# Part of the first pair of the second attention moved into the last pairs of the low-rank stage

## The chip, the cores and the metric

The kernel runs on one core of one Trainium2 chip. It is written with one instruction stream per engine (TensorE, VectorE, ScalarE, GpSimd and the DMA queue of SyncE; in the profile PE, DVE, ACT, POOL and SP), and the streams meet at semaphores only. The metric is the time of one execution on the device in microseconds; the kernel before has a median of 566.26 us over 3 runs (565.19 to 566.5).

## The reference

A batch of 16 x 64 rows of 512 numbers passes through two layers. Each of the four steps adds its result to x:

```
x = x + L0_xattn(layernorm(x), ctx, ...)     # attention over channels
x = x + L0_ffn(layernorm(x), A, B, Wr, br)   # low rank, routed
x = x + L1_xattn(layernorm(x), ctx, ctx, w_q, w_k, w_v, w_out, mask)
x = x + L1_ffn(layernorm(x), ...)            # 16 experts, top 2, and a shared one

def L0_ffn(x, A, B, Wr, br):
    scores = H * softmax(x @ Wr.T + br)
    low = einsum('bsd,hrd->bshr', x, A)
    return 2.0 * einsum('bshr,hor,bsh->bso', low, B, scores)

def L1_xattn(q, k, v, w_q, w_k, w_v, w_out, mask):
    query, key, value = q @ w_q.T, k @ w_k.T, v @ w_v.T   # 32 heads of 16 for queries, 8 groups for keys, values
    attention = softmax(where(mask, query . key / 4, min))
    return (attention . value) @ w_out.T
```

Keys and values of the second attention come from ctx alone; only its queries need the x that the low-rank step leaves.

## The kernel before

The 1024 rows stand in X as 8 tiles of 128 rows (two batch entries each, "pairs" in the code; PAIRS is 8). Each step is a loop over the pairs on every engine. `run_pairs` writes out pair 0, runs pairs 1 to 6 as a loop of three turns with two pairs each, and writes out pair 7. `run_pairs_a` writes out pair 0, loops over pairs 1 to 4 in two turns, and writes out pairs 5, 6 and 7. There is no planner: within each engine the order is the order in which the functions are called, and every wait is a count on a semaphore.

The low-rank stage (names ending in `_b`). For a pair, DVE makes the layer norm XN (L764), TensorE turns it into a bank (`rows_b`, L1326), ACT copies it to XNT (L601), TensorE multiplies it with `lora_in` (`low_rank`, L1333). DVE and ACT make the weights from the logits (`softmax_b`: L906, L908, L910, L914; the exponential is L606), TensorE turns them (L1348), ACT copies them (L611), TensorE makes the result (`result_b`, L1340), and DVE adds it to X (`residual_b`, L920) and takes the row statistics (L782). `aggregate` (L787, DVE) and `make_rstd` (L387, L389, POOL) turn the statistics of four tiles at a time into the factors of the next layer norm. The turned rows alternate between banks 0 and 1, the low-rank products between 2 and 3, the results between 5 and 7; bank 4 holds the turned weights.

The second attention (names ending in `_c`). Ahead of its own loop over the pairs it handles pair 0 alone. POOL copies the context to CT (`ctx_rows_c`, L463). TensorE makes keys and values of the pair into bank 6 (`keys_values_c`, L1379 and L1383); ACT copies the keys to KTh and the values, in four pieces, to Vbd (L625, L631); DVE makes KTl, the low part of the keys, from bank 6 and KTh (`keys_low`, L953); POOL multiplies KTh and KTl with a mask into the block-diagonal Kbd (`keys_c`, L479, four instructions on the tiles XNTh and XNTl). In the meantime DVE makes XN of the pair (`normalised_c`, L764), TensorE turns it into bank 4 (`rows_c`, L1371), ACT copies it to XNT (L620), and TensorE makes the queries into bank 5 (`queries_c`, L1394). ACT and DVE split these into Qh and Ql (L636, L959, both on the tiles SXh and SXl), and then come the scores (L1219 to L1221 and L1407), the softmax (L969, L973, L642), turning (L1415) and the values (L1429).

Before the change, TensorE finishes all eight low-rank pairs and the last result product, and then issues keys and values, `rows_c` and the queries of pair 0 of the second attention. ACT and DVE have the same order: first everything of the low-rank loop, then `keys_values_c` (ACT) or `keys_low` (DVE), then the rest. On DVE `residual_b` of pair 7 comes after `normalised_c`; on POOL both `make_rstd` of the phase stand ahead of `keys_c`. The matmuls here are fp32, and the profile shows two instructions for each of `low_rank`, `result_b`, keys, values and queries.

SP's queue fetches nothing in this stretch. The context (`ctx_t`) and the weights of the second attention are loaded long before it.

Of the kernel before, what the change touches and what calls it, by code (L numbers as in the profile page):

```python
# [51 lines left out]
def build(nc, io):  # L52
    with ExitStack() as ctx:
# [196 lines left out]
        ZEROED = 12  # L250
        WEIGHED = 25
# [130 lines left out]
        def _(gp):  # L382
# [83 lines left out]
            ctx_rows_c(None, 0)  # L466
            make_rstd(2, 0)
            make_rstd(2, 1)
# [16 lines left out]
            ctx_rows_c(None, 1)  # L485
# [47 lines left out]
        def _(act):  # L533
# [69 lines left out]
            def pair_b(base, p):  # L603
                u = p % 2
                act.wait_ge(b_mx, count(base, p, 1, 1))
                act.activation(lexp[:, u, :], logits[:, u, :], ACT.Exp, bias=lmax[:, u:u + 1],  # L606
                               accum_out=lsum[:, u:u + 1]).then_inc(b_exp, 1)
                if p + 1 < PAIRS:
                    rows_b(base, p + 1)
                act.wait_ge(b_lwt, count(base, p, 1, 1))  # L610
                act.activation(low_wT[:, u, :], bank(4)[:, 0:P], ACT.Copy).then_inc(b_lwT, 1)  # L611

            rows_b(None, 0)
            run_pairs(act, pair_b)

            act.wait_ge(constants_set, 6)

            def rows_c(base, p):
                act.wait_ge(c_tr, count(base, p, 1, 1))
                act.activation(XNT[:, p % 2].rearrange("p h t -> p (h t)"), bank(4), ACT.Copy).then_inc(c_xnt, 1)  # L620

            def keys_values_c(base, p):
                u = p % 2
                act.wait_ge(c_kv, count(base, p, 1, 1))
                act.activation(KTh[:, u, :], bank(6)[:, 0:P], ACT.Copy).then_inc(c_k, 1)  # L625
                if p >= 2:
                    act.wait_ge(c_pv, count(base, p, UNITS, -UNITS))
                v4 = bank(6)[:, P:2 * P].rearrange("p (a g d) -> p a g d", a=4, g=2)
                for b in range(2):
                    for g2 in range(2):  # L630
                        act.activation(Vbd[half[g2], u, b, :, DH * g2:DH * g2 + DH], v4[half[b], :, g2, :],  # L631
                                       ACT.Copy).then_inc(c_v, 1)

# [37 lines left out]
            keys_values_c(None, 0)  # L671
            rows_c(None, 0)
# [89 lines left out]
        def _(dve):  # L762
# [161 lines left out]
            def pair_b(base, p):  # L924
                if p + 1 < PAIRS:
                    if p == 1:
                        rstd_ready(1, 1)
                    normalised_b(base, p + 1)
                softmax_b(base, p)
                if p:  # L930
                    residual_b(base, p - 1)

            rstd_ready(1, 0)
            normalised_b(None, 0)
            residual(None, PAIRS - 1)
            statistics(PAIRS - 1, a_x, PAIRS)
            aggregate(1, 1)

            run_pairs(dve, pair_b)
            aggregate(2, 0)  # L940


# [5 lines left out]
            def keys_low(base, p):  # L948
                dve.wait_ge(c_k, count(base, p, 1, 1))
                dve.wait_ge(c_v, count(base, p, 4, 4))  # L950
                if p >= 2:
                    dve.wait_ge(c_kbd, count(base, p, 4, -4))
                dve.tensor_tensor(KTl[:, p % 2, :], bank(6)[:, 0:P], KTh[:, p % 2, :].bitcast(F32),  # L953
                                  op=ALU.subtract).then_inc(c_kl, 1)

# [61 lines left out]
            keys_low(None, 0)  # L1017
            rstd_ready(2, 0)
            normalised_c(None, 0)
# [193 lines left out]
        def _(pe):  # L1213
# [128 lines left out]
            def pair_b(base, p):  # L1342
                if p:
                    result_b(base, p - 1)
                if p + 1 < PAIRS:
                    rows_b(base, p + 1)
                pe.wait_ge(b_lw, count(base, p, 1, 1))
                pe.transpose(bank(4)[:, 0:P], low_w[:, p % 2, :], ident[:, :]).then_inc(b_lwt, 1)  # L1348
                if p + 1 < PAIRS:
                    low_rank(base, p + 1)  # L1350

            rows_b(None, 0)
            low_rank(None, 0)
            run_pairs(pe, pair_b)
            result_b(None, PAIRS - 1)

            pe.wait_ge(ld_wc, 80)  # L1360
            pe.wait_ge(ld_ctxt, 16)
            pe.wait_ge(constants_set, 6)

            def rows_c(base, p):


                if p:
                    pe.wait_ge(c_sub, count(base, p, UNITS, 2 - UNITS))
                pe.wait_ge(c_xn, count(base, p, 1, 1))
                for h in range(HC):  # L1370
                    last = pe.transpose(bank(4)[:, h * P:(h + 1) * P], XN[:, p % 2, h * P:(h + 1) * P], ident[:, :])  # L1371
                last.then_inc(c_tr, 1)
# [14 lines left out]
            def queries_c(base, p):  # L1387
# [8 lines left out]
                last.then_inc(c_qps, 1)  # L1396

# [244 lines left out]
```

## Time and profile before

| | |
|---|---|
| time, median of 3 | 566.26 us (565.19 to 566.5) |
| profiled execution | 566.99 us |
| span from the first to the last instruction | 565.1 us |
| mean granted TensorE clock | 0.954 |
| PE, weight load | 475.7 us busy (84%), 374.4 us (66%) |
| DVE, ACT, POOL | 381.0 us (67%), 253.5 us (45%), 256.2 us (45%) |
| chain that ended last, by engine | PE 42%, issue 19%, DVE 16%, POOL 10%, ACT 8%, DMA 3% |

The profile is of one execution. Busy time is the time in which at least one instruction of an engine runs; matmuls are pipelined, so their printed ends overlap the next one's start. The chain that ended last is followed back from the last instruction, at each step to what released it. The low-rank stage runs from about 154 to 183 us of the span, the second attention from there to about 340 us.

### The profile page before, as it was taken

The page shows a single profiled execution, that of the slowest core. Times are in us where ns is not written, and L with a number is a line of the kernel's source. Part 1 is how long each engine was busy: PE and PEld are TensorE (multiplying, and loading weights), DVE is VectorE, ACT ScalarE, POOL GpSimd, SP SyncE. Part 2 cuts the span into 40 slices and gives each one's busy share as a digit, 9 for nine tenths or more (in the row PEclk, how much of TensorE's full clock was granted, in tenths as well). Part 3 has the DMA queues.
Part 4 walks back from the last instruction along what each step waited for, and adds up shares of the span by engine and source line. Part 5 has one row for each costly group of instructions (what it writes and reads, how often), then busy time and mean ns, then how long its engine had stood idle before and what let it go on. Part 6 is the DMA issues. An engine that isn't in the chain of part 4 may idle for free.

```text
span 565.1 us, 10667 instructions
## 1 busy us (share of the span) xinstructions
PE 475.7 (84%) x3494; PEld 374.4 (66%) x3494; DVE 381.0 (67%) x777; ACT 253.5 (45%) x538; POOL 256.2 (45%) x227
## 2 busy tenths in 40 slices
PE   0688999999878689999999967999688888888993
PEld 0456766666645578888888647778566666666872
DVE  4667777677587357977778846764377777777367
ACT  0456665565633155443444413312266676665210
POOL 3365464645560461133321204337376666666460
PEclk9799999999999899999999976699799999999997
DMA  5930000004940000000000000025889999995373
GB/s 174 342 127 2 2 0 0 1 2 164 406 175 0 0 1 2 2 0 0 0 0 0 1 0 2 0 89 222 289 307 376 361 363 355 363 354 196 108 219 139
DMA packets 32078, 72.64 MB, mean 129 GB/s; under 512 B 4913, under 2 KB 5425, under 8 KB 31665
## 3 DMA queue, kind: packets, MB, share of 16 engines
q1 hardware_dynamic: 23984, 55.64, 26.9%
q0 software_dynamic: 2560, 8.39, 4.5%
q10 hardware_dynamic: 5504, 8.23, 3.9%
q8 instruction: 17, 0.28, 0.2%
q14 instruction: 13, 0.10, 0.0%
HBM read 49.44 MB, written 22.81 MB: 128 GB/s over the span
## 4 chain that ended last, share of the span: by engine, by line
PE 42%; issue 19%; DVE 16%; POOL 10%; ACT 8%; DMA 3%; SPq 1%; DVEq 0%; ACTq 0%; POOLq 0%
PE banks L1219 6%; PE banks L1394 5%; PE banks L1221 5%; PE banks L1220 5%; POOL PT L442 4%; DVE Wh L1160 3%; ACT SXh L718 3%; PE banks L1429 3%; POOL Pb L440 3%; POOL xs L509 3%; PE banks L1415 2%; PE banks L1564 2%; DVE Vs L1181 2%; DMA X<-in_x 2%; DVE Vs L1177 2%
## 5 line engine op out<-in xcount | busy, mean ns | idle before, releaser
L440 POOL TENSOR_TENSOR Pb<-Pb,rsums 128x512 f32<-128x512 f32 x32 | 34.9, 1090 | 57.4 <-DVE rsums L846 57.4
L1219 PE MATMUL banks<-Wh,SXh 128*128 128x256 f32 (+1 forms) x156 | 51.7, 332 | 6.7 <-DVE SXl L1099 6.1
L516 POOL TENSOR_TENSOR Wl<-Pb,Wh 128x1024 fp32r<-128x1024 f32 x17 | 40.6, 2390 | 25.0 <-ACT Wh L714 25.0
L479 POOL TENSOR_TENSOR XNTh<-KTh,block_mask 128x512 fp32r<-128x512 f32 x16 | 16.7, 1045 | 76.7 <-DVE KTl L953 76.7
L841 DVE TENSOR_REDUCE neg_max<-banks 128x1 f32<-128x512 f32 x64 | 41.0, 684 | 13.9 <-PE banks L1257 13.9
L1220 PE MATMUL banks<-Wl,SXh 128*128 128x256 f32 (+1 forms) x156 | 48.7, 312 | 0.0
L1221 PE MATMUL banks<-Wh,SXl 128*128 128x256 f32 (+1 forms) x156 | 48.5, 311 | 0.0
L516 POOL TENSOR_TENSOR Wl<-PT,Wh 128x1024 fp32r<-128x1024 f32 x16 | 38.6, 2412 | 20.8 <-ACT Wh L714 20.8
L648 ACT ACTIVATE PT<-banks 128x512 f32<-128x512 f32 x32 | 19.1, 598 | 55.2 <-PE banks L1415 55.2
L564 ACT ACTIVATE Pb<-banks,neg_max 128x512 f32<-128x512 f32 x32 | 22.0, 689 | 41.2 <-DVE neg_max L841 41.2
L1219 PEld LDWEIGHTS banks<-Wh,SXh 128*128 128x128 f32 x156 | 30.5, 196 | 11.2 <-DVE SXl L1099 7.0
L1283 PE MATMUL banks<-PT,Vs 128*64 128x128 f32 x512 | 34.8, 279 | 0.0
L442 POOL TENSOR_TENSOR PT<-PT,rsums 128x512 f32<-128x512 f32 x32 | 33.5, 1046 | 0.0
L981 DVE RECIPROCAL crec<-banks 128x128 f32<-128x128 f32 x32 | 30.4, 949 | 3.2 <-PE banks L1429 3.2
L1283 PEld LDWEIGHTS banks<-PT,Vs 128*64 128x64 f32 x512 | 27.3, 136 | 7.8 <-issue 7.0
L1394 PEld LDWEIGHTS banks<-XNT,w1q 128*128 128x128 f32 x256 | 31.2, 200 | 1.6 <-DVE X L920 1.0
L1394 PE MATMUL banks<-XNT,w1q 128*128 128x128 f32 x256 | 31.4, 283 | 0.8 <-ACT XNT L620 0.8
L1220 PEld LDWEIGHTS banks<-Wl,SXh 128*128 128x128 f32 x156 | 30.6, 196 | 1.5
L1221 PEld LDWEIGHTS banks<-Wh,SXl 128*128 128x128 f32 x156 | 30.5, 195 | 1.7
L387 POOL TENSOR_SCALAR var_eps<-mean_var 128x4 f32<-128x4 f32 x8 | 2.1, 257 | 62.0 <-DVE mean_var L787 62.0
L852 DVE COPY PT<-banks 128x512 f32<-128x512 f32 x32 | 21.9, 685 | 10.0 <-PE banks L1269 9.8
L1564 PE MATMUL banks<-ident,Vs 128*128 128x128 f32 x31 | 10.3, 333 | 20.5 <-DVE Vs L1181 20.5
(217 smaller groups left out, 1364.5 us busy)
## 6 DMA issues: line engine op xcount, KB each, us to landing
Pb<-in_w_all SPq DMA_DIRECT2D x17, 512.0 KB, 5.5
xs<-zeros SPq DMA_DIRECT2D x8, 1024.0 KB, 13.9
PT<-in_w_all SPq DMA_DIRECT2D x16, 512.0 KB, 5.5
ys<-CTX ACTq DMA_DIRECT2D x31, 256.0 KB, 5.2
Pb<-in_w_all SPq DMA_DIRECT2D x17, 256.0 KB, 4.2
Pb<-xs SPq DMA_DIRECT2D x16, 256.0 KB, 5.5
PT<-in_w_all SPq DMA_DIRECT2D x16, 256.0 KB, 4.4
PT<-xs SPq DMA_DIRECT2D x15, 256.0 KB, 5.6
```

The lines of the kernel that those rows point to most:

```text
L440: gp.tensor_tensor(p_rows(n, 0), p_rows(n, 0), rsums[:, 2 * n:2 * n + 1].broadcast_to([P, D]), op=ALU.mult).then_inc(a_norm, 1)
L442: gp.tensor_tensor(p_rows(n, 1), p_rows(n, 1), rsums[:, 2 * n + 1:2 * n + 2].broadcast_to([P, D]), op=ALU.mult).then_inc(a_norm, 1)
L516: gp.tensor_tensor(Wl[:, v, 0:W_GU], raw_gu(s % RAW), Wh[:, v, 0:W_GU].bitcast(F32), op=ALU.subtract).then_inc(r_wlg, 1)
L564: act.activation(p_rows(n, b), bank(s_bank), ACT.Exp, bias=neg_max[:, s_bank:s_bank + 1], accum_out=sums[:, 2 * n + b:2 * n + b + 1]).then ...
L841: dve.tensor_reduce(neg_max[:, s_bank:s_bank + 1], bank(s_bank), AX.X, ALU.max, negate=True).then_inc(a_max, 1)
L852: dve.tensor_copy(PT[:, n % 2, 0, :], bank(4)).then_inc(a_ptD, 1)
L981: dve.reciprocal(crec[:, j % 2, :], total).then_inc(c_rec, 1)
L1219: pe.matmul(out, lhs_h, rhs_h, start=first, stop=False)
L1220: pe.matmul(out, lhs_h, rhs_l, start=False, stop=False)
L1221: return pe.matmul(out, lhs_l, rhs_h, start=False, stop=final)
L1283: last = pe.matmul(bank(PV)[half[b], n * P:(n + 1) * P], Vs[:, p % 2, sc, half[b]], PT[:, n % 2, b, sc * P:(sc + 1) * P], start=(sc == 0), ...
L1394: last = pe.matmul(by_head[:, :, hd, :], w1q[:, h, hd, :], XNT[:, p % 2, h, :], start=(h == 0), stop=(h == HC - 1))
```

## The change

The keys and values of pair 0 are issued on TensorE at the end of the low-rank pair 5, and their copies on ACT and their low part on DVE at the end of pair 6. The first half's statistics are aggregated at the end of pair 5. The layer norm of the second attention's pair 0 is made on DVE after the softmax of pair 7 and before the residual of pair 6. TensorE turns it, now into bank 0, ahead of the result product of pair 7, and issues the queries once the residual of pair 6 (the last reader of bank 5) is done; the wait for the last residual stands ahead of the scores. The low-rank loop takes `run_pairs_a`'s form. On POOL the second `ctx_rows_c` moves ahead of the first `make_rstd` of the phase, and the second `make_rstd` behind the first `keys_c`. The functions themselves are unchanged but for the bank of `rows_c`; moved definitions are left out here.

```diff
 # GpSimd
             ctx_rows_c(None, 0)
+            ctx_rows_c(None, 1)
             make_rstd(2, 0)
-            make_rstd(2, 1)
...
             keys_c(None, 0)
-            ctx_rows_c(None, 1)
+            make_rstd(2, 1)
             gp.wait_ge(c_wh, 1)
 # ScalarE
             def rows_c(base, p):
                 act.wait_ge(c_tr, count(base, p, 1, 1))
-                act.activation(XNT[:, p % 2].rearrange("p h t -> p (h t)"), bank(4), ACT.Copy).then_inc(c_xnt, 1)
+                rows = bank(0 if base is None and p == 0 else 4)
+                act.activation(XNT[:, p % 2].rearrange("p h t -> p (h t)"), rows, ACT.Copy).then_inc(c_xnt, 1)
...
                 act.activation(low_wT[:, u, :], bank(4)[:, 0:P], ACT.Copy).then_inc(b_lwT, 1)
+                if p == PAIRS - 2:
+                    act.wait_ge(constants_set, CONSTANTS)
+                    keys_values_c(None, 0)
 
             rows_b(None, 0)
-            run_pairs(act, pair_b)
-
-            act.wait_ge(constants_set, 6)
+            run_pairs_a(act, pair_b)
+            act.wait_ge(b_low, PAIRS - 1)
+            rows_c(None, 0)
...
-            keys_values_c(None, 0)
-            rows_c(None, 0)
             queries_c(None, 0)
             exp_c(None, 0, 0)
 # VectorE, pair_b
                 softmax_b(base, p)
+                if p == PAIRS - 1:
+                    rstd_ready(2, 0)
+                    dve.wait_ge(b_tr, PAIRS - 1)
+                    normalised_c(None, 0)
                 if p:
                     residual_b(base, p - 1)
+                if p == PAIRS - 3:
+                    aggregate(2, 0)
+                if p == PAIRS - 2:
+                    keys_low(None, 0)
...
-            run_pairs(dve, pair_b)
-            aggregate(2, 0)
+            run_pairs_a(dve, pair_b)
...
-            keys_low(None, 0)
-            rstd_ready(2, 0)
-            normalised_c(None, 0)
             residual_b(None, PAIRS - 1)
             aggregate(2, 1)
             queries_low(None, 0)
 # TensorE
                 pe.wait_ge(c_xn, count(base, p, 1, 1))
+                rows = bank(0 if base is None and p == 0 else 4)
                 for h in range(HC):
-                    last = pe.transpose(bank(4)[:, h * P:(h + 1) * P], XN[:, p % 2, h * P:(h + 1) * P], ident[:, :])
+                    last = pe.transpose(rows[:, h * P:(h + 1) * P], XN[:, p % 2, h * P:(h + 1) * P], ident[:, :])
...
                 if p + 1 < PAIRS:
                     low_rank(base, p + 1)
+                if p == PAIRS - 3:
+                    pe.wait_ge(ld_wc, 80)
+                    pe.wait_ge(ld_ctxt, 16)
+                    pe.wait_ge(constants_set, CONSTANTS)
+                    keys_values_c(None, 0)
 
             rows_b(None, 0)
             low_rank(None, 0)
-            run_pairs(pe, pair_b)
+            run_pairs_a(pe, pair_b)
+            rows_c(None, 0)
             result_b(None, PAIRS - 1)
...
-            pe.wait_ge(ld_wc, 80)
-            pe.wait_ge(ld_ctxt, 16)
-            pe.wait_ge(constants_set, 6)
...
-            keys_values_c(None, 0)
-            rows_c(None, 0)
+            pe.wait_ge(b_x, PAIRS - 1)
+            queries_c(None, 0)
             pe.wait_ge(b_x, PAIRS)
-            queries_c(None, 0)
             scores_c(None, 0, 0)
```

## Rows read from the trace of the kernel before

**Rows 1.** Chain of waits, 144 to 212 us: start us, duration us, what.

```profile
176.00 1.19 PE banks L1333 x8
177.19 0.86 PE banks L1340 x2
...
179.18 1.21 PE banks L1333 x8
...
183.40 0.89 PE banks L1379 x8
184.29 0.91 PE banks L1383 x8
...
186.70 0.55 DVE XN L764
...
187.29 0.67 PE banks L1371 x4
...
188.72 5.31 PE banks L1394 x32
...
195.44 0.50 PE banks L1219
...
204.75 3.57 PE banks L1394 x32
```

**Rows 2.** Timeline of TensorE; in brackets idle time before and its releaser.

```profile
161.54 0.66 PE L1326 MATMUL banks<-ident,XN 128*128 128x128 f32 x4 [1.43 <-DVE XN L764]
...
181.58 0.33 PE L1348 MATMUL banks<-ident,PT 128*128 128x128 f32 x1 [0.35 <-DVE PT L910]
...
187.29 0.66 PE L1371 MATMUL banks<-ident,XN 128*128 128x128 f32 x4 [2.11 <-DVE XN L764]
...
195.44 0.50 PE L1219 MATMUL banks<-XNTh,SXh 128*128 128x512 f32 x1 [1.41 <-DVE SXl L959]
```

**Rows 3.** Short windows: length, busy us of each engine, granted clock, DMA share, GB/s.

```profile
158.00:161.40 3.40, 2.11 (x11) 1.26 (x11) 3.20 (x1) 0.28 (x2) 3.40 (x2) 1.00 1.00 387
...
185.20:188.44 3.24, 0.66 (x4) 0.42 (x4) 1.92 (x4) 1.49 (x6) 0.00 (x0) 1.00 0.00 0
188.44:191.86 3.42, 3.13 (x15) 3.17 (x16) 0.56 (x5) 0.14 (x1) 2.65 (x4) 0.50 0.00 0
...
194.00:197.40 3.40, 1.99 (x9) 1.42 (x8) 1.39 (x3) 0.60 (x1) 1.06 (x2) 1.00 0.00 0
```

**Rows 4.** Timeline of ACT around the seam.

```profile
178.53 0.60 ACT L601 ACTIVATE XNT<-banks 128x512 f32<-128x512 f32 x1 [0.39 <-PE banks L1326]
179.02 0.27 ACT L611 ACTIVATE PT<-banks 128x128 f32<-128x128 f32 x1
...
185.28 0.28 ACT L625 ACTIVATE KTh<-banks 128x128 fp32r<-128x128 f32 x1 [3.06 <-PE banks L1383]
185.45 0.93 ACT L631 ACTIVATE Vbd<-banks 64x64 f32<-64x64 f32 x4
```

**Rows 5.** Timeline of DVE in the low-rank stage and the seam.

```profile
158.20 3.29 DVE L764 TENSOR_SCALAR XN<-X,mean_var,rstd 128x512 f32 x1 [0.28 <-issue]
...
180.41 0.17 DVE L906 TENSOR_TENSOR logits<-banks,br 128x8 f32<-128x8 f32 x1 [0.40 <-PE banks L1333]
...
181.51 0.73 DVE L920 SCALAR_TENSOR_TENSOR X<-banks,lrec,X 128x512 f32<-128x512 f32 x1
...
182.89 0.36 DVE L787 BATCH_NORM_AGGREGATE mean_var<-stats 128x2 f32<-128x6 f32 x4
186.49 0.29 DVE L953 TENSOR_TENSOR KTl<-banks,KTh 128x128 f32<-128x128 f32 x1 [3.24 <-ACT Vbd L631]
```

**Rows 6.** Timeline of POOL, at the stage's start and in the seam.

```profile
157.78 3.42 POOL L457 TENSOR_TENSOR Wl<-Pb,Wh 128x1536 fp32r<-128x1536 f32 x1
...
190.46 1.04 POOL L479 TENSOR_TENSOR XNTh<-KTh,block_mask 128x512 fp32r<-128x512 f32 x1
...
193.46 1.04 POOL L479 TENSOR_TENSOR XNTl<-KTl,block_mask 128x512 fp32r<-128x512 f32 x1
```

More of the change, by code:

```diff
@@ L250, in build @@
         ZEROED = 12
+        CONSTANTS = 6
         WEIGHED = 25
@@ L601, in rows_b @@
                 act.activation(XNT[:, p % 2].rearrange("p h t -> p (h t)"), bank(p % 2), ACT.Copy).then_inc(b_xnt, 1)
[L603 to L613, printed above, removed]
-            run_pairs(act, pair_b)
-            act.wait_ge(constants_set, 6)
             def rows_c(base, p):
                 act.wait_ge(c_tr, count(base, p, 1, 1))
-                act.activation(XNT[:, p % 2].rearrange("p h t -> p (h t)"), bank(4), ACT.Copy).then_inc(c_xnt, 1)
+                rows = bank(0 if base is None and p == 0 else 4)
+                act.activation(XNT[:, p % 2].rearrange("p h t -> p (h t)"), rows, ACT.Copy).then_inc(c_xnt, 1)
             def keys_values_c(base, p):
@@ L632, in keys_values_c, with pair_b @@
                                        ACT.Copy).then_inc(c_v, 1)
+            def pair_b(base, p):
+                u = p % 2
+                act.wait_ge(b_mx, count(base, p, 1, 1))
+                act.activation(lexp[:, u, :], logits[:, u, :], ACT.Exp, bias=lmax[:, u:u + 1],
+                               accum_out=lsum[:, u:u + 1]).then_inc(b_exp, 1)
+                if p + 1 < PAIRS:
+                    rows_b(base, p + 1)
+                act.wait_ge(b_lwt, count(base, p, 1, 1))
+                act.activation(low_wT[:, u, :], bank(4)[:, 0:P], ACT.Copy).then_inc(b_lwT, 1)
+                if p == PAIRS - 2:
+                    act.wait_ge(constants_set, CONSTANTS)
+                    keys_values_c(None, 0)
+            rows_b(None, 0)
+            run_pairs_a(act, pair_b)
+            act.wait_ge(b_low, PAIRS - 1)
+            rows_c(None, 0)
             def queries_c(base, p):
@@ L922, in residual_b @@
                 statistics(count(base, p, 1, 0), b_x, count(base, p, 1, 1))
[L924 to L937, printed above, removed]
-            run_pairs(dve, pair_b)
-            aggregate(2, 0)
             def normalised_c(base, p):
@@ L954, in keys_low, with pair_b @@
                                   op=ALU.subtract).then_inc(c_kl, 1)
+            def pair_b(base, p):
+                if p + 1 < PAIRS:
+                    if p == 1:
+                        rstd_ready(1, 1)
+                    normalised_b(base, p + 1)
+                softmax_b(base, p)
+                if p == PAIRS - 1:
+                    rstd_ready(2, 0)
+                    dve.wait_ge(b_tr, PAIRS - 1)
+                    normalised_c(None, 0)
+                if p:
+                    residual_b(base, p - 1)
+                if p == PAIRS - 3:
+                    aggregate(2, 0)
+                if p == PAIRS - 2:
+                    keys_low(None, 0)
+            rstd_ready(1, 0)
+            normalised_b(None, 0)
+            residual(None, PAIRS - 1)
+            statistics(PAIRS - 1, a_x, PAIRS)
+            aggregate(1, 1)
+            run_pairs_a(dve, pair_b)
             def queries_low(base, p):
@@ L1340, in result_b @@
                 pe.matmul(bank(5 + 2 * (p % 2)), low_wT[:, p % 2, :], lora_out[:, :], start=True, stop=True).then_inc(b_y, 1)
[L1342 to L1353, printed above, removed]
-            run_pairs(pe, pair_b)
-            result_b(None, PAIRS - 1)
-            pe.wait_ge(ld_wc, 80)
-            pe.wait_ge(ld_ctxt, 16)
-            pe.wait_ge(constants_set, 6)
             def rows_c(base, p):
@@ L1396, in queries_c, with pair_b @@
                 last.then_inc(c_qps, 1)
+            def pair_b(base, p):
+                if p:
+                    result_b(base, p - 1)
+                if p + 1 < PAIRS:
+                    rows_b(base, p + 1)
+                pe.wait_ge(b_lw, count(base, p, 1, 1))
+                pe.transpose(bank(4)[:, 0:P], low_w[:, p % 2, :], ident[:, :]).then_inc(b_lwt, 1)
+                if p + 1 < PAIRS:
+                    low_rank(base, p + 1)
+                if p == PAIRS - 3:
[3 more added lines that the diff above has]
+                    keys_values_c(None, 0)
+            rows_b(None, 0)
+            low_rank(None, 0)
+            run_pairs_a(pe, pair_b)
+            rows_c(None, 0)
+            result_b(None, PAIRS - 1)
             def scores_c(base, p, j):
```

## The prediction

> **What bounds the kernel now.** I read the page's chain of waits first, then the chain for the stretch around the seam between the low-rank stage and the second attention, then each engine's timeline there, then short windows of the granted clock. The reader is to see a seam of one strand. The last low-rank product (L1333) ends at 179.18 + 1.21 = 180.39, and the first query product (L1394) starts at 188.72 [rows 1]. Those 8.33 us are a chain in which one engine works at a time: the softmax of pair 7, its result product, keys and values of the second attention (L1379, L1383), the ACT copies behind them, KTl and XN on DVE, the turning of XN (L1371), its copy XNT, and then the queries. TensorE waits 2.11 us for XN in it [rows 2]. After this gap the granted clock falls: 185.20 to 188.44 holds 0.66 us of TensorE work at 1.00, and 188.44 to 191.86 runs at 0.50, which is the 1.2 of its two levels (1.2 and 2.4 GHz) [rows 3]. The 32 query instructions therefore take 5.31 us, where the next pair's 32 take 3.57 [rows 1]. Gaps of 1.43 and 1.41 us elsewhere [rows 2] lie in stretches that stay at 1.00 [rows 3]. So the seam is worth about 8 us of exposed latency and 1.74 us of clock.
>
> **The change, part by part.** The sum is made on the profiled execution: 566.99 us, of which 565.1 is span and 1.89 lies around it. The median of the timed runs is 566.26, so 0.73 comes off at the end.
>
> *Keys and values on TensorE.* Sixteen products (L1379, L1383) leave the seam, where they took 0.89 + 0.91 = 1.80 us, and stand after the low-rank product of pair 6, at 176.00 + 1.19 = 177.19 [rows 1]. What follows on TensorE (result of pair 5, turning of pair 7, turning of the weights, product of pair 7) all queues behind them. TensorE's waits there are for the copy that it feeds itself, so they remain and hide nothing; the most that could be absorbed is one wait of the 0.35 us kind [rows 2]. Bounds 1.45 to 1.80; I take 1.80, as the row after L1333 (L1340 at 177.19) starts without a gap [rows 1]. The product of pair 7 then starts at 180.98 and ends at 182.19.
>
> *ACT.* KTh and four Vbd copies now stand between the weights' copy of pair 6 and the exponential of pair 7. Shifted by 1.80, XNT of pair 7 starts at 180.33 and the weights' copy runs from 180.82 to 181.09; from KTh to the end of the last Vbd is 185.45 + 0.93 - 185.28 = 1.10, so they end by 182.19 [rows 4]. The exponential isn't wanted before then: no cost on ACT itself, because the 1.80 us shift covers it.
>
> *KTl on DVE.* It starts 186.49 - 185.28 = 1.21 after KTh [rows 4, 5], so at 182.30, and the softmax of pair 7 is queued behind it. The next DVE instruction starts 0.21 after KTl (186.49 to 186.70) [rows 1, 5], so the logits start at 182.51. Unhindered they would start at 180.41 + 1.80 = 182.21 [rows 5]. Cost 0.30; it is nothing if ACT is quicker, and 0.5 if ACT also waits between its copies.
>
> *The other DVE edits.* The four aggregations (0.36 us [rows 5]) move into pair 5. They push the softmax of pair 6 back 0.36, but its transpose now waits 1.80 us longer for TensorE anyway. Without that cover they would cost 0.36. Their consumer on POOL, the rstd of the first half, then is ready long before XN.
>
> *XN, its turning, and the result of pair 7.* From logits to the DVE operation after the reciprocal is 181.51 - 180.41 = 1.10 [rows 5], so XN issues at 183.61 and, alone, takes 0.55 [rows 1]: end 184.16. L1371 starts 0.04 behind it. From L1371 to the queries is 188.72 - 187.29 = 1.43 [rows 1, 2]. TensorE now also puts the result product of pair 7 between them: 0.67 + 0.86 = 1.53 (0.67 is L1371 in the gap, 0.86 is L1340 [rows 1]). The longer of both counts: queries at 184.20 + 1.53 = 185.73. They wait for the residual of pair 6 too; its DVE operation (0.73 [rows 5]) follows XN, at about 184.2 to 184.9, in time.
>
> *POOL against XN.* New is that the four block-diagonal products (L479, 1.04 us each [rows 6]) start as soon as KTl is there (182.30 + 0.29 = 182.59) and so run when XN issues. The trace shows what that does: the XN that issued at 158.20, 0.42 us into a POOL product of 3.42 us, lasted 3.29 instead of 0.55 and ended 0.29 after that product's end at 161.20 [rows 1, 5, 6]. XN issues at 183.61, within 0.1 us of the border between the first and the second product. So it loses between nothing and 1.04. Neither side is nearer; I take the middle, 0.5, and keep both ends. Queries at 186.2.
>
> The Trainium skill, "SBUF — State Buffer", section on the two separate sides, says that VectorE in a two-port mode and GpSimd take one shared port pair as an exclusive lock for a whole instruction, whichever starts first, and the other blocks until it ends. That speaks against this change. By it the loss would be nothing if XN starts first and otherwise the rest of the product that is running, at most 1.04, which is what the row of 158.20 bears out.
>
> *Sum up to the queries:* 188.72 - 186.2 = 2.5 us gained (2.0 to 3.0, and 0.35 more if a wait absorbs a part of the products).
>
> *Clock.* TensorE's longest gap from 182 to 186 is the one before L1371: from the end of the weights' transpose, 182.51 + 1.17 (180.41 to 181.58) + 0.33 = 184.01 [rows 2, 5], to 184.20 or, with the wait for POOL, up to 185.2. That is shorter than the 1.43 and 1.41 that did no harm. So I take the queries at the full clock: 3.57 instead of 5.31, 1.74 gained [rows 1]. Bounds: nothing, if the clock falls as before, and worse if it falls later (rivals).
>
> *Moved within POOL, and the loops.* The second CTX copy goes ahead, to where POOL next waits for the statistics of the first half; at its old place it followed the products, and its reader is the pair after. The rstd of the second half moves behind the block-diagonal products; it is wanted only in pair 1. Two low-rank pairs leave the loop and are written out: one loop turn less on each engine. No row prices that on TensorE (L1340 behind L1333 at 177.19 lies inside a turn [rows 1]); I bound it by the one wait of 0.35 us on either side [rows 2] and take nothing, the value of that nearest row. No DMA is moved, and nothing on SP waits for any of it.
>
> *What is late next.* Scores need Kbd. The four products end near 186.7, or 187.2 if XN cuts in; scores come 195.44 - 194.03 = 1.41 after the queries' end [rows 1], so near 191.2. Kbd is no bound. From there every engine does what it did, only earlier.
>
> Sum: 2.5 + 1.74 = 4.2. 566.99 - 4.2 = 562.8 for a profiled execution, 562.0 for the median.
>
> **The rivals.**
> *The clock falls all the same.* For it: waits before the turned weights, before L1371 and before the queries still stand in a row; against it: the gaps of 1.4 us at 1.00 [rows 2, 3]. If it falls as before, the 1.74 stays lost: 563.7. If all 32 run at the lower level, 15 of them took 191.86 - 188.72 = 3.14, so 0.21 each [rows 1, 3], 6.7 in all: 3.57 becomes 6.7, 565.1.
>
> *POOL keeps XN out for all four products.* This is the one that ends slower. The place is XN behind L479, with L1371 behind XN and the result product behind L1371. The products would end at 182.59 + 4.04 (190.46 to 194.50 [rows 6]) = 186.63, XN at 186.92, queries at 186.96 + 1.53 = 188.5, no earlier than before. TensorE would have idled from 184.01 to 186.96, a longer gap than the 2.11 of before, and the queries would all run at 0.21 us: end 195.2 instead of 194.03, 1.2 us slower, 567.4. It decides once XN ends later than 194.03 - 6.7 - 1.57 = 185.8. For it: L479 starts at once after L479 [rows 6]. Against it: the XN of 158.20 got in between two POOL products [rows 5, 6].
>
> *The time is given back later.* The whole seam moves, but the gaps right behind it (1.41 before the scores, then the first softmax) meet the clock in another phase; if it falls there, some 1.7 us go, and with the 0.5 and the 1.04 of POOL in full the rest of the gain shrinks below what can be told: 565 to 566. For it: 194.00 to 197.40 is the thinnest stretch after the seam; against it: it stayed at 1.00 [rows 3].
>
> **How the numbers follow.** About 0.3% (1.7 us) is what a measurement of this kernel can tell from no change. Forecast 0.64; clock falls all the same 0.18; POOL keeps XN out 0.07 (0.02 of it beyond 0.3%); given back later 0.08; something that I don't see, slower, 0.03. Faster: 0.64 + 0.18 = 0.82. Same: 0.05 + 0.08 = 0.13. Slower: 0.02 + 0.03 = 0.05. The range runs from the forecast with no wait for POOL and a part of the products absorbed (562.0 - 0.5 - 0.35 = 561.1, less 0.3 for the lower half of the runs' own spread: 560.8) to the clock rival with the full wait for POOL and the same spread (563.7 + 0.5 + 0.3 = 564.5).
>
> **What would show it.** Right: L1379 and L1383 directly behind the seventh L1333 and the eighth 1.8 us later; L1394's 32 instructions in about 3.6 us at a granted clock of 1.00, starting 3.5 to 4.5 us after the eighth L1333 has ended, against 8.33; XN of the second attention between 0.55 and 1.5 us long, ending with a border of L479. Wrong: a granted clock of 0.5 under the queries; XN ending only after the fourth L479; a softmax of pair 7 that waits over 0.5 us for KTl; or an L1394 that starts on time with scores that still start at 195.

## The result, and the profile after

The changed kernel takes 560.94 us (median of 6 runs, 560.25 to 561.26) beside 566.06 us of the kernel before in the same session: ratio 0.9911, 95% interval [0.9898, 0.9923], 5.1 us less. Run again in two later sessions it gave 0.9895 [0.9877, 0.9914] and 0.9918 [0.9895, 0.9942]. The profiled execution took 561.23 us with a span of 559.5; the mean granted clock is 0.964 (0.954 before). The forecast was 562.0, range 560.8 to 564.5: the direction and the size hold, the median lies near the range's lower end.

The chain of waits of the changed kernel through the seam (start us, duration us, what), to be held against [rows 1]:

```profile
177.09 0.89 PE banks L1364 x8
177.98 0.89 PE banks L1368 x8
178.87 0.86 PE banks L1346 x2
...
182.12 0.29 DVE KTl L937
...
185.52 3.79 PE banks L1379 x32
...
190.76 0.47 PE banks L1225
```

L1364 and L1368 are the keys and values, L1346 the result product, L1379 the queries, L1225 the first score. Keys and values stand behind the product of pair 6 and take 177.09 to 178.87, 1.78 us, all of it on TensorE's path as the forecast had it. The queries start at 185.52 instead of 188.72 and take 3.79 instead of 5.31. The first score starts at 190.76 instead of 195.44: 4.68 us are gained up to there.

TensorE in the same stretch (in brackets idle time before, and what ended it), against [rows 2]:

```profile
175.89 1.19 PE L1339 MATMUL banks<-lora_in,XNT 128*128 128x136 f32 x8 [0.36 <-ACT XNT L602]
...
180.92 1.19 PE L1339 MATMUL banks<-lora_in,XNT 128*128 128x136 f32 x8 [0.64 <-ACT XNT L602]
...
184.00 0.66 PE L1356 MATMUL banks<-ident,XN 128*128 128x128 f32 x4 [0.19 <-DVE XN L767]
...
185.50 3.81 PE L1379 MATMUL banks<-XNT,w1q 128*128 128x128 f32 x32
```

L1339 is the low-rank product (of pair 6, then of pair 7), L1356 the turning of XN. The 2.11 us gap ahead of the turned rows is 0.19 us; the longest wait left up to the queries is the 0.64 us ahead of the last low-rank product. Short windows of the granted clock (length, busy us of PE, PEld, DVE, ACT and POOL, clock, DMA share, GB/s), against [rows 3]:

```profile
185.50:189.30 3.80, 3.80 (x33) 3.61 (x32) 1.82 (x6) 0.00 (x0) 2.62 (x4) 1.00 0.02 4
...
328.30:331.70 3.40, 3.40 (x8) 2.71 (x9) 0.00 (x0) 0.00 (x0) 0.00 (x0) 0.52 0.00 0
331.70:332.90 1.20, 1.20 (x5) 0.61 (x3) 0.00 (x0) 0.00 (x0) 0.00 (x0) 0.93 0.00 0
```

The first window is the queries, at the 2.4 GHz level throughout. The other two are the last projection of the second attention, 140 us later, and matter below: there the clock is low and comes back before the projection ends.

XN on DVE and the block-diagonal products on POOL, against [rows 5, 6]:

```profile
183.42 0.53 DVE L767 TENSOR_SCALAR XN<-X,mean_var,rstd 128x512 f32<-128x512 f32 x1
```

```profile
182.56 1.04 POOL L480 TENSOR_TENSOR XNTh<-KTh,block_mask 128x512 fp32r<-128x512 f32 x1 [4.05 <-DVE KTl L937]
183.56 1.29 POOL L480 TENSOR_TENSOR XNTl<-KTl,block_mask 128x512 fp32r<-128x512 f32 x1
```

XN issued 0.18 us before the first product ended and lasted 0.53, no longer than anywhere else; the second product, 1.29 instead of 1.04, bore the cost.

### The profile page after: what moved, and what is told of

Read it like the earlier page. It is cut to its first block, busy times and chain, and to the rows that moved or that the text cites. A ratio compares the mean times of both kernels' runs of the same rounds, so it can differ in the third digit from the quotient of the medians.

```text
span 559.5 us, 10647 instructions
## 1 busy us (share of the span) xinstructions
PE 473.6 (85%) x3494; PEld 373.4 (67%) x3494; DVE 381.7 (68%) x777; ACT 253.4 (45%) x538; POOL 256.7 (46%) x227
## 4 chain that ended last, share of the span: by engine, by line
PE 42%; issue 20%; DVE 17%; POOL 9%; ACT 8%; DMA 3%; DVEq 1%; SPq 0%; ACTq 0%; POOLq 0%
PE banks L1225 6%; PE banks L1379 5%; PE banks L1226 5%; PE banks L1227 5%; POOL PT L443 4%; DVE Wh L1166 3%; ACT SXh L721 3%; PE banks L1436 3%; POOL Pb L441 3%; POOL xs L510 3%; PE banks L1422 2%; PE banks L1570 2%; PE banks L1487 2%; DVE Vs L1187 2%; PE banks L1263 2%
## 5 line engine op out<-in xcount | busy, mean ns | idle before, releaser
L1225 PE MATMUL banks<-Wh,SXh 128*128 128x256 f32 (+1 forms) x156 | 51.4, 330 | 6.9 <-DVE SXl L1105 6.1
L1225 PEld LDWEIGHTS banks<-Wh,SXh 128*128 128x128 f32 x156 | 30.3, 194 | 11.3 <-DVE SXl L1105 7.0
L1379 PEld LDWEIGHTS banks<-XNT,w1q 128*128 128x128 f32 x256 | 29.7, 192 | 1.4 <-issue 0.8
L1379 PE MATMUL banks<-XNT,w1q 128*128 128x128 f32 x256 | 29.9, 275 | 0.0
L647 ACT ACTIVATE Pb<-PT 128x512 f32<-128x512 f32 x32 | 20.2, 632 | 15.2 <-DVE PT L982 15.2
```

The source lines that it names most:

```text
L1225: pe.matmul(out, lhs_h, rhs_h, start=first, stop=False)
L1379: last = pe.matmul(by_head[:, :, hd, :], w1q[:, h, hd, :], XNT[:, p % 2, h, :], start=(h == 0), stop=(h == HC - 1))
```

## Where the 5.1 us came from

Up to the first score the profiles differ by 4.68 us: 1.5 is the clock under the queries (5.31 against 3.79), and the other 3.2 the shorter chain (0.1 of it lies ahead of the seam). The spans differ by 5.6. The missing 0.9 is not in the seam. Between the first score and the last projection the distance is the same in both kernels (137.54 us, from 195.44 to 332.98 and from 190.76 to 328.30). The last projection itself then takes 5.5 us in the kernel before and 4.6 in the changed one. First and last of its twelve products, in the kernel before:

```profile
332.98 0.79 PE L1219 MATMUL banks<-XNTh,OTh 128*128 128x512 f32 x1 [3.51 <-DVE OTl L964]
...
337.84 0.63 PE L1221 MATMUL banks<-XNTh,OTl 128*128 128x512 f32 x1
```

and in the changed kernel:

```profile
328.30 0.68 PE L1225 MATMUL banks<-XNTh,OTh 128*128 128x512 f32 x1 [3.51 <-DVE OTl L973]
...
332.51 0.39 PE L1227 MATMUL banks<-XNTh,OTl 128*128 128x512 f32 x1
```

A product at the full clock prints 0.39, one at half 0.63. The kernel before has all of them at half, the changed one has the last ones at full. Nobody edited this stretch; it starts behind the same gap of 3.51 us.

The projection is not the only such place. In the gate stage behind it, which scores the 16 experts and works in two halves, the 32 gate products of each half show the same two levels: at a granted clock of 0.50 they take 6.85 us in both kernels, at 0.96 and 0.93 they take 3.75 and 3.85. In the kernel before the first half's are the slow ones (L1481; L1219 at 360.62 opens the stage behind):

```profile
343.62 6.85 PE L1481 MATMUL banks<-gate_t,XNT 128*128 128x16 f32 x32
...
355.48 3.75 PE L1481 MATMUL banks<-gate_t,XNT 128*128 128x16 f32 x32
360.62 0.77 PE L1219 MATMUL banks<-XNTh,Wh 128*128 128x512 f32 x1 [1.39 <-POOL XNTl L498]
```

and in the changed kernel (L1487, L1225) the second half's:

```profile
338.81 3.85 PE L1487 MATMUL banks<-gate_t,XNT 128*128 128x16 f32 x32
...
347.67 6.85 PE L1487 MATMUL banks<-gate_t,XNT 128*128 128x16 f32 x32
355.20 0.77 PE L1225 MATMUL banks<-XNTh,Wh 128*128 128x512 f32 x1 [0.69 <-DVE glog L1048]
```

The changed kernel's lead therefore grows to 7.8 us at the start of the second half (352.01 against 344.20) and is back at 5.4 at the stage behind. It is 6.05 at POOL's first dispatch (its first DMA_INDIRECT, 375.14 against 369.09) and 5.6 at the end. So the 0.9 is what is left of several swings of the clock; that it equals the projection's share is chance.

## The experiments

All ratios are to the kernel before, run in the same session. Positions in a trace are compared across the seam, from the start of the seventh or of the last low-rank product, since the stages ahead differ from one execution to another: the seventh starts at 174.54 us in one profile and at 176.53 in another. From it to the first score it takes 195.44 - 176.00 = 19.44 us in the kernel before and 190.76 - 175.89 = 14.87 in the changed one.

**Fill the gap of the kernel before (x1_fill).** Two more products, result unused, between the values and the turning of XN:

```diff
             keys_values_c(None, 0)
+            for _ in range(2):
+                pe.matmul(bank(2), ident[:, :], lora_out[:, :], start=True, stop=True)
             rows_c(None, 0)
             pe.wait_ge(b_x, PAIRS)
```

> The kernel before, with two extra products (0.86 us each, result not used) on TensorE between the values and the turning of XN, in the gap of 2.11 us; nothing else is earlier or later. Theory: 1.5 to 1.7 us of the gain is TensorE's clock, which fell behind this gap. Then the granted clock stays at 1.00 under the 32 query instructions, they take 3.6 to 3.8 us instead of 5.31, and the kernel is about 1.6 us faster than before (564.4). Rival: the whole gain is latency and the clock under the queries is bound to something else; then the queries take 5.3 us and the time stays at 566.

Measured: 563.26 us, ratio 0.995 [0.9936, 0.9964]. TensorE's timeline:

```profile
178.83 1.19 PE L1333 MATMUL banks<-lora_in,XNT 128*128 128x136 f32 x8 [0.32 <-ACT XNT L601]
...
184.68 1.88 PE L1463 MATMUL banks<-lora_out,ident 128*128 128x512 f32 x4
...
188.38 3.81 PE L1394 MATMUL banks<-XNT,w1q 128*128 128x128 f32 x32 [0.78 <-ACT XNT L620]
193.60 0.50 PE L1219 MATMUL banks<-XNTh,SXh 128*128 128x512 f32 x1 [1.41 <-DVE SXl L959]
```

L1463 is the filling. From the last low-rank product to the first score it takes 193.60 - 178.83 = 14.77 us, where the kernel before takes 195.44 - 179.18 = 16.26: 1.49 less, all of it in the queries, which start as late as before (9.55 against 9.54 us after that product) and take 3.81. So the fall of the clock under the queries belongs to this gap, and work without any use in the gap removes it. The kernel gained 3.0 us and not the 1.6 that were expected: 0.9 more is the last projection, which takes 4.6 us here as in the changed kernel (331.18 to 335.78), and 0.35 lies ahead of the seam.

**Keys and values alone (x2_keys).** XN, its turning and the queries go back to their old order:

```diff
-                if p == PAIRS - 1:
-                    rstd_ready(2, 0)
-                    dve.wait_ge(b_tr, PAIRS - 1)
-                    normalised_c(None, 0)
...
-            rows_c(None, 0)
             result_b(None, PAIRS - 1)
+            rows_c(None, 0)
...
-            pe.wait_ge(b_x, PAIRS - 1)
+            pe.wait_ge(b_x, PAIRS)
             queries_c(None, 0)
```

> The change with the keys and values alone: XN, its turning and the queries stay behind the last residuals and the last result product, as before. Theory (each part shortens the seam by what no longer stands in its chain): low-rank product of pair 7 ends 1.8 us later, XN follows the residual of pair 6 and ends near 185.5, queries start at 186.9 to 187.5 and run at the full clock: 2.8 to 3.4 us faster than before (562.7 to 563.3). Rival (the keys' move gives nothing as its 1.8 us are paid in the low-rank stage, all of the gain is from XN and the rows): less than 0.8 us faster.

Measured: 563.84 us, ratio 0.9932 [0.9903, 0.996], with a wide spread of the single runs (558.7 to 564.4); the median lies 0.5 us behind the expected stretch, and the rival (less than 0.8 us) is out.

```profile
176.20 1.19 PE L1337 MATMUL banks<-lora_in,XNT 128*128 128x136 f32 x8 [0.36 <-ACT XNT L602]
...
187.74 3.81 PE L1377 MATMUL banks<-XNT,w1q 128*128 128x128 f32 x32 [0.84 <-ACT XNT L607]
192.96 0.50 PE L1223 MATMUL banks<-XNTh,SXh 128*128 128x512 f32 x1 [1.41 <-DVE SXl L964]
```

The queries start 0.2 us past the expected stretch and take 3.81. The seam takes 192.96 - 176.20 = 16.76 us, 2.7 less than before. XN's wait for POOL, 0.54 us, is in it:

```profile
185.11 1.08 DVE L767 TENSOR_SCALAR XN<-X,mean_var,rstd 128x512 f32<-128x512 f32 x1
```

```profile
184.87 1.04 POOL L480 TENSOR_TENSOR XNTh<-KTh,block_mask 128x512 fp32r<-128x512 f32 x1
185.87 1.22 POOL L480 TENSOR_TENSOR XNTl<-KTl,block_mask 128x512 fp32r<-128x512 f32 x1
```

XN issued at 185.11 into the third product, which ends at 185.91, and ended at 186.19: 1.08 instead of 0.54. The fourth product then lasted 1.22.

**XN, rows and queries alone (x3_rows).** Keys and values are issued behind the last result product, their copies and low part at the seam (the lines that go at the old place, and ScalarE's, are left out):

```diff
             rows_c(None, 0)
             result_b(None, PAIRS - 1)
+            pe.wait_ge(ld_wc, 80)
+            pe.wait_ge(ld_ctxt, 16)
+            pe.wait_ge(constants_set, CONSTANTS)
+            keys_values_c(None, 0)
...
             aggregate(2, 1)
+            keys_low(None, 0)
             queries_low(None, 0)
```

> The change with XN, its turning and the early queries alone: keys and values are issued behind the last result product and ahead of the queries, their copies and low part at the seam. Theory: the 1.8 us of keys and values are on TensorE's path at either place, so queries start at 185.2 to 185.5, as in the changed kernel, and the time is within 0.4 us of it (560.6 to 561.3). Rival (keys and values are hidden in the low-rank stage and their move is worth 1.8 us or more): 562.7 or slower.

Measured: 560.26 us, ratio 0.99 [0.9883, 0.9917]; the changed kernel in the same session (a1_after) 560.41 us, ratio 0.9895 [0.9877, 0.9914].

> The changed kernel again, for comparison on the same chip: 560.9, 5.1 us faster than before.

```profile
176.33 1.19 PE L1337 MATMUL banks<-lora_in,XNT 128*128 128x136 f32 x8 [0.36 <-ACT XNT L602]
...
183.83 1.05 PE L1362 MATMUL banks<-CTX,w1k 128*128 128x128 f32 x8
...
185.62 3.74 PE L1377 MATMUL banks<-XNT,w1q 128*128 128x128 f32 x32
190.81 0.47 PE L1223 MATMUL banks<-XNTh,SXh 128*128 128x512 f32 x1 [1.46 <-DVE SXl L965]
```

The seam takes 190.81 - 176.33 = 14.48 us, 0.4 less than in the changed kernel, and the medians can't be told apart. So with XN and the queries moved, the move of keys and values gains nothing: they are 1.8 us of TensorE's path in the low-rank stage or 1.8 us ahead of the queries, and in the low-rank stage a little more (KTl then stands 0.2 us in front of the softmax). Each half of the change alone brings a part (2.7 and 5.0 us across the seam, 4.6 with both), and they don't add: what both take away is largely the same wait.

**A longer POOL product under XN (x4_pool).** One product of 128x1536 between KTl and the block-diagonal products:

```diff
+            gp.wait_ge(c_kl, 1)
+            gp.wait_ge(ld_wc, 80)
+            gp.tensor_tensor(w1ol[:, 0:3], w1o[:, 0:3, :], w1o[:, 0:3, :], op=ALU.mult)
             keys_c(None, 0)
```

> The changed kernel with one extra POOL product of 128x1536 (result overwritten later) between KTl and the four block-diagonal products, so that it runs when XN issues. Theory (XN waits for the POOL instruction that is running, to its end): the product runs from 182.6 to about 186.0, XN ends at 186.3 instead of 183.95, queries start near 187.8 instead of 185.5, 2.3 us later. TensorE idles from 183.8 to 186.3, longer than the 2.11 us of the kernel before, so the clock may fall again and the queries may take up to 5.3 us: 563.0 to 564.7. Rival (XN cuts into a running POOL product or is not held by it): 560.4 to 561.2, as the changed kernel.

Measured: 563.85 us, ratio 0.9955 [0.993, 0.998]: 2.5 us less than before where the change gave 5.1, and within the expected stretch.

```profile
182.07 2.10 DVE L770 TENSOR_SCALAR XN<-X,mean_var,rstd 128x512 f32<-128x512 f32 x1
```

```profile
181.14 2.75 POOL L487 TENSOR_TENSOR XNTl<-w1o 128x1536 fp32r<-128x1536 f32 x1 [3.98 <-DVE KTl L940]
```

```profile
179.57 1.19 PE L1342 MATMUL banks<-lora_in,XNT 128*128 128x136 f32 x8 [0.64 <-ACT XNT L605]
...
184.23 1.11 PE L1359 MATMUL banks<-ident,XN 128*128 128x128 f32 x4 [1.76 <-DVE XN L770]
185.14 1.91 PE L1349 MATMUL banks<-lora_out,PT 128*128 128x512 f32 x2
186.84 3.89 PE L1382 MATMUL banks<-XNT,w1q 128*128 128x128 f32 x32
192.19 0.47 PE L1228 MATMUL banks<-XNTh,SXh 128*128 128x512 f32 x1 [1.46 <-issue]
```

The product took 2.75 us, not the 3.4 that was expected of it, and ended at 183.89; XN ended at 184.17, 0.28 behind it. So XN waits for the end of the running product and not for the whole row of them, in a second kernel. From the last low-rank product to the first score it is 12.62 us against 190.76 - 180.92 = 9.84 in the changed kernel, 2.78 more: 1.57 are XN's longer duration, and the rest is the clock, which fell again, this time under the turned rows and the result product (1.11 and 1.91 us instead of 0.66 and 1.02), and was back for most of the queries.

**Keys and values apart (x5_late), and the last result behind the queries (x6_later).** The core of x5_late, with one more semaphore for the keys:

```diff
 # TensorE
                 if p:
                     result_b(base, p - 1)
+                if p == PAIRS - 1:
+                    keys_first()
...
             queries_c(None, 0)
+            values_first()
 # ScalarE: KTh ahead of the last low_wT, the Vbd copies behind Qh
 # VectorE: keys_low(None, 0) behind residual_b of pair 6
```

x6_later has `keys_first()` behind `rows_c(None, 0)`, `result_b(None, PAIRS - 1)` behind the queries, the last residual with its statistics behind the layer norm of the next pair, and POOL's second `make_rstd` one instruction later.

> The changed kernel with keys and values apart: keys on TensorE between the result product of pair 6 and the turned weights of pair 7 (into a wait of 0.5 us), KTh ahead of the weights' copy of pair 7, KTl behind the residual of pair 6, values behind the queries, in the wait of 1.45 us before the scores. Theory (the 1.8 us of keys and values are on the path at the place of the change and can be taken off it): the product of pair 7 ends 1.8 us earlier, of which the keys take back 0.4 to 0.9; queries start at 183.8 to 184.3 instead of 185.5, 1.2 to 1.7 us faster than the changed kernel: 558.9 to 559.6. Rival (the block-diagonal products or Vbd then come too late, or TensorE's clock falls): within 0.5 us of the changed kernel.

> As the run with keys and values apart, but the keys stand behind the turning of XN, in the wait for its copy, and the result product of pair 7 stands behind the queries, its residual and the second half's statistics behind the layer norm of the next pair. Theory: queries start when XNT is there, near 183.4, 2.0 us earlier than in the changed kernel: 558.5 to 559.0. Rival (the late residual or the late rstd holds the next pair): as the changed kernel or slower.

Measured: x5_late 559.46 us, ratio 0.9877 [0.9849, 0.9905]; x6_later 560.31 us, ratio 0.9866 [0.9822, 0.9909], with single runs from 553.8 to 560.9. The first median lies in its expected stretch, the second misses its own by 1.3 us, and these intervals don't set either apart from the changed kernel.

```profile
178.71 1.19 PE L1343 MATMUL banks<-lora_in,XNT 128*128 128x136 f32 x8 [0.42 <-ACT XNT L602]
...
180.60 1.05 PE L1381 MATMUL banks<-CTX,w1k 128*128 128x128 f32 x8
...
188.40 0.47 PE L1229 MATMUL banks<-XNTh,SXh 128*128 128x512 f32 x1 [0.57 <-issue]
```

```profile
179.29 1.19 PE L1343 MATMUL banks<-lora_in,XNT 128*128 128x136 f32 x8 [0.42 <-ACT XNT L602]
...
189.02 0.48 PE L1229 MATMUL banks<-XNTh,SXh 128*128 128x512 f32 x1
```

At the seam both do what was expected: from the last low-rank product's start to the first score 9.69 and 9.73 us. The changed kernel has 9.84, but there this product stands behind the 1.78 us of keys and values, so the gain is 1.9 us in each. Keys and values thus cost next to nothing where TensorE had waited. A part of the gain is lost again further on. Their last projections take 5.4 and 5.5 us (325.90 to 331.34, 326.55 to 332.04) instead of 4.6, at half the clock up to the last product. At the first dispatch of POOL, 40 us later (369.09 in the changed kernel, 367.97 and 368.90 here), 1.1 and 0.2 us are left of the 2.4 and 1.7 by which the first score came earlier (188.40 and 189.02 against 190.76).

**Fill the later gaps (x7_fill_end, x8_late_fill, x9_before_fill, x10_later_fill).** The same edit on the changed kernel, on x5_late, on the kernel before and on x6_later:

```diff
+            for _ in range(3):
+                pe.matmul(bank(5), ident[:, :], lora_out[:, :], start=True, stop=True)
             project(None, PAIRS - 1, range(HEADS_PER_GROUP))
+            for _ in range(2):
+                pe.matmul(bank(5), ident[:, :], lora_out[:, :], start=True, stop=True)
             pe.wait_ge(c_x, PAIRS)
```

> The changed kernel with extra products (0.86 us each at the full clock, results not used) in two later gaps of TensorE: three in the 3.5 us before the last projection of the second attention, two in the 2.5 us behind it. Theory (what differed between the profiles beyond the seam, 0.9 us, is the clock under that projection, where it falls behind the gap at a time that differs from run to run): the twelve products of the projection take about 2.8 us instead of 3.8 to 4.6, the turning behind it 1.8 instead of 3.5: 1.0 to 3.0 us faster than the changed kernel, 557.5 to 559.5. Rival (that stretch is slow for another reason): 560.4 to 561.2.

> Keys and values apart, as in that earlier run, together with the extra products in the two later gaps. Theory: what is saved at the seam (1.9 us against the changed kernel in the profiles) is partly lost again where the clock falls in the last projection; with the extra products there both gains add up: 4.2 + 1.9 us less than the changed kernel, 554.3 to 555.5. Rival (they don't add, as something behind the second attention takes up the seam's gain): 556.0 to 557.0, as with the extra products alone.

> The kernel before with the extra products in the two later gaps and no other edit. Theory (the later gaps and the seam are independent): 3.5 to 5.5 us faster than the kernel before, 560.8 to 562.5, about what the whole change gave. Rival (the products help only at the phase that the changed kernel happens to have): within 1.5 us of before.

> The run with keys behind the turning of XN and the last result behind the queries, together with the extra products in the two later gaps. Theory: it saves 1.9 us at the seam like the run with keys and values apart, and its median stood 0.9 above that one's because the clock fell further in the last projection; with the products it comes out the same: 554.3 to 555.5. Rival (its late residual and late statistics cost in the next pairs): 555.7 or slower.

> The changed kernel again, for comparison on the same chip: 560.4 to 561.2.

| run | median us | ratio to before, same session |
|---|---|---|
| changed kernel again (a2_after) | 560.42 | 0.9918 [0.9895, 0.9942] |
| x7_fill_end (changed, filled) | 556.56 | 0.9835 [0.9812, 0.9858] |
| x8_late_fill (x5_late, filled) | 556.83 | 0.9834 [0.981, 0.9859] |
| x9_before_fill (before, filled) | 562.92 | 0.9956 [0.994, 0.9973] |
| x10_later_fill (x6_later, filled) | 557.7 | 0.985 [0.9819, 0.9881] |

The filled changed kernel, TensorE through the end of the second attention and the second half of the gate stage (L1476 is the filling, L1225 the projection, L1486 and L1491 the turning and the gate):

```profile
325.42 2.84 PE L1476 MATMUL banks<-lora_out,ident 128*128 128x512 f32 x6
329.00 0.50 PE L1225 MATMUL banks<-XNTh,OTh 128*128 128x512 f32 x1 [0.74 <-DVE OTl L973]
...
331.67 0.39 PE L1227 MATMUL banks<-XNTh,OTl 128*128 128x512 f32 x1
...
334.61 2.21 PE L1486 MATMUL banks<-ident,XN 128*128 128x128 f32 x16 [0.83 <-DVE XN L767]
...
342.89 3.67 PE L1486 MATMUL banks<-ident,XN 128*128 128x128 f32 x16 [2.59 <-DVE XN L767]
346.35 4.00 PE L1491 MATMUL banks<-gate_t,XNT 128*128 128x16 f32 x32
```

The projection takes 3.1 us (329.00 to 332.06) with every product at full clock, and the turning behind it 2.21 instead of 3.53. This version beats both kernels, by about 9 us and 4 us, and that is more than the 1.0 to 3.0 us that were expected against the changed kernel. The projection gives 1.5 us of it. What the shorter turning saves is mostly lost to a longer wait of the second half for XN (2.59 us, 1.55 in the changed kernel). The largest piece was not expected and lies in the unedited second half of the gate stage, whose 32 products take 4.00 us instead of 6.85. x9_before_fill gained 2.5 us where 3.5 to 5.5 were expected; its projection too takes 3.1 us instead of 5.5, so that step is right, but the gate products' first half then took 3.64 us instead of 6.85 and the second half gave that back (6.85, 3.75 in the kernel before). And the expectation that the gains of x5_late and of the filling add up is wrong: x8_late_fill is no faster than x7_fill_end, and x10_later_fill, expected at 554.3 to 555.5 as well, came in at 557.7. The second half of the gate stage in x8_late_fill:

```profile
344.04 6.85 PE L1508 MATMUL banks<-gate_t,XNT 128*128 128x16 f32 x32
351.58 0.77 PE L1229 MATMUL banks<-XNTh,Wh 128*128 128x512 f32 x1 [0.69 <-DVE glog L1052]
```

The gate products take 6.85 us at half the clock, 4.00 in x7_fill_end, and the stage behind starts at 351.58 against 351.51. x8_late_fill had come out of the seam 2.4 us earlier than this execution of x7_fill_end (first score 189.05 against 191.40), and all of it has been given back to the clock there.

**All profiles side by side.** Durations in us, each from one profiled execution: the seam from the seventh low-rank product to the first score, the twelve products of the last projection, the 32 gate products of each half. Then what the four come to less than in the kernel before, and by how much the kernel was faster (its ratio, of 566 us).

| kernel | seam | projection | gate, first half | gate, second half | four together, less | faster by |
|---|---|---|---|---|---|---|
| before | 19.44 | 5.49 | 6.85 | 3.75 | | |
| changed | 14.87 | 4.60 | 3.85 | 6.85 | 5.4 | 5.0 |
| x1_fill | 17.95 | 4.60 | 6.85 | 3.87 | 2.3 | 2.8 |
| x2_keys | 16.76 | 5.49 | 6.85 | 3.75 | 2.7 | 3.8 |
| x3_rows | 14.48 | 4.60 | 3.92 | 6.85 | 5.7 | 5.7 |
| x4_pool | 17.65 | 4.61 | 3.94 | 6.84 | 2.5 | 2.5 |
| x5_late | 12.92 | 5.44 | 4.06 | 6.85 | 6.3 | 7.0 |
| x6_later | 12.96 | 5.49 | 6.85 | 3.94 | 6.3 | 7.6 |
| x7_fill_end | 14.87 | 3.06 | 3.64 | 4.00 | 10.0 | 9.3 |
| x8_late_fill | 12.91 | 3.07 | 3.64 | 6.85 | 9.1 | 9.4 |
| x9_before_fill | 19.37 | 3.06 | 3.64 | 6.85 | 2.6 | 2.5 |
| x10_later_fill | 12.96 | 3.07 | 3.64 | 6.84 | 9.0 | 8.5 |

The four stretches account for every kernel's gain to within 1.3 us. The seam follows the edits. In the kernels without the later filling one gate half is slow, and which one changes without any edit there. In the four with it the first half is always the fast one, also where it was slow without (the kernel before, x6_later), but the second is slow in all but x7_fill_end.

## Why the prediction held, and where it missed

- *Keys and values, 1.80 us on TensorE's path:* 1.78, and x3_rows shows that they cost the same at the other place. In the forecast's sum their 1.80 leaves the seam and comes back in the low-rank stage, so this part of the change gains nothing by it. The runs agree: with XN and the queries moved, leaving them in the seam gives the same time.
- *KTl in front of the softmax of pair 7, 0.30:* the last low-rank product ends at 180.92 + 1.19 = 182.11 and the logits start at 182.33, 0.2.
- *From XN to the queries, 1.53:* XN ends at 183.95, the queries start at 185.50, 1.55. That is 3.4 us after the last low-rank product has ended; the forecast's sign was 3.5 to 4.5.
- *POOL against XN, 0.5 between nothing and 1.04:* nothing was paid, as XN issued 0.18 us before the end of the first product. The mechanism is there (0.54 in x2_keys, 1.57 in x4_pool), the middle was too high by 0.5 for this place. That the border fell so well is luck: the forecast had XN within 0.1 us of it and could not say on which side. Where XN is held it ends 0.28 us behind the product, 0.25 less than the 0.53 it lasts alone, so by estimate a rest of up to 0.25 us costs it nothing. The Trainium skill's rule in "SBUF — State Buffer", section on the two separate sides, that the one that starts first holds the shared pair for a whole instruction, agrees with XN's 2.10 us in x4_pool, and equally with the 1.29 us of the POOL product that XN held up.
- *Clock under the queries, 1.74:* 1.5 (3.74 to 3.81 us for the queries in all kernels that keep it). x1_fill shows that this part is the gap's.
- *"From there every engine does what it did, only earlier":* this is the step that failed. The last projection took 0.9 us less in all three profiles of the changed kernel, and more or less in other kernels; the gate products took 3.0 us less in the first half and 3.1 more in the second. The profiled execution came out 5.76 us shorter where 4.2 were forecast. Of the 1.5 more, 0.4 lie in the seam (the 0.5 of POOL that was not paid and some smaller terms, against the 0.2 by which the clock under the queries gave less) and 0.9 behind it, where the forecast had nothing; the rest lies outside the span. That the swings there nearly cancel, so that the time still lies in the range, is luck.
- *Rivals:* POOL never kept XN out for all four products, not even behind a longer one (x4_pool). The clock did not fall at the seam. "Given back later" did not happen to the change on balance: 2.4 us of its lead go in the second half of the gate stage, but about as much had been gained in the first. It did happen to x5_late, x6_later, x8_late_fill and x10_later_fill. The places are others than the rival named: the last projection and the gate stage, not the wait ahead of the scores.

What stays open: why the clock comes back inside the last projection when it starts at 328.3 and not, or only under the last product, when it starts at 333.0, 330.5 or 325.9, and which half of the gate stage is slow. The runs show where it was low, and that with work in the two gaps the projection and the gate's first half run at the full clock, not what sets the moment. No run filled the wait between the two halves of the gate stage.

## What to carry to other kernels

When a seam between two stages is one strand, look for the wait that the queue order alone creates: here it was enough to put the next stage's layer norm, turning and first products ahead of the last residuals. The 1.8 us of independent products cost the same at two places on the busy engine's path, and came off it only when they were put into its waits (x5_late, x6_later). Price the clock behind each TensorE gap as a term of its own, and check it by filling the gap with products of no use before rearranging anything: at the seam it gave 1.5 us in x1_fill, at the last projection 1.5 us on the changed kernel and 2.4 on the kernel before. What the clock does in the stages behind can add to such a gain or take it back. A gain of 2 us ahead of a stretch that runs at the lower clock may not arrive; compare landmarks behind that stretch, not only the seam.

## What the runs showed of the hardware that was not expected

A DVE instruction that waits for POOL gets in between two POOL instructions issued back to back, ends 0.28 us after the first (x2_keys, x4_pool), and lengthens the second by 0.18 us (1.22 instead of 1.04; in the changed kernel, where it issued 0.18 us ahead of the border and did not lose anything, by 0.25). The same instructions of the gate stage's second half (32 products with 16 columns) took 4.00 us in x7_fill_end and 6.85 in x8_late_fill, which differ in nothing but the seam, some 150 us ahead; in the kernel before they took 6.85 us in the first half and 3.75 in the second.
